# Two attention stacks with a semaphore each, and a transpose per tile between stages

**Trace summary.** The page is one execution under the profiler, slowest core; times in us unless marked ns, Lnnn a source line. Parts: engine busy times, 40 slices in busy tenths (PEclk is TensorE's granted clock), DMA queues, the critical chain, the costliest instruction groups (busy, mean ns, idle before and its releaser), DMA issues. The chain is left out here.

```text
span 832.1 us, 10805 instructions; the slowest of 8 cores (824.4 to 832.1 us)
## 1 busy us (share of the span) xinstructions
PE 647.6 (78%) x3649; PEld 386.4 (46%) x3649; DVE 527.6 (63%) x1437; ACT 356.2 (43%) x586; POOL 206.3 (25%) x289
## 2 busy tenths in 40 slices
PE   0999668999999996998896967996684506767975
PEld 0786354454455453776784542222352303433443
DVE  5466974778877776452685667872668478266622
ACT  1454355666666663332454321465223332222541
POOL 0200313444443341443841160000013104000000
PEclk9999778999999996999899885898696556566986
DMA  9100000000000000000300003000000000020000
GB/s 272 48 0 1 0 26 1 2 1 2 1 2 1 1 2 0 1 1 1 102 1 1 1 1 67 1 1 2 0 1 0 0 0 1 0 48 21 3 1 13
DMA packets 5503, 13.06 MB, mean 16 GB/s; under 512 B 1128, under 2 KB 4040, under 8 KB 5064
## 3 DMA queue, kind: packets, MB, share of 16 engines
q1 hardware_dynamic: 5016, 9.38, 4.1%
q10 hardware_dynamic: 432, 2.99, 1.3%
HBM read 9.25 MB, written 0.26 MB: 11 GB/s over the span
## 5 line engine op out<-in xcount | busy, mean ns | idle before, releaser
L1637 DVE TENSOR_REDUCE a_mx<-PS 128x1 f32<-128x512 f32 (+3 forms) x128 | 68.5, 584 | 28.8 <-PE PS L1467 17.2
L1577 ACT ACTIVATE a_Pb<-PS 128x1024 f32<-128x1024 f32 (+3 forms) x64 | 52.9, 865 | 67.5 <-PE PS L1502 35.3
L1887 PE MATMUL PS<-XT,W 128*128 128x512 f32 (+1 forms) x112 | 61.7, 663 | 0.0
L476 ACT ACTIVATE r_gates<-PS,W 128x256 f32<-128x256 f32 x96 | 41.0, 474 | 46.8 <-PE PS L433 44.7
L1465 PE MATMUL PS<-Ks,Qs 128*128 128x512 bf16 (+3 forms) x128 | 46.6, 417 | 13.3 <-DMA Ks<-a_kparts 9.5
L2220 DVE TENSOR_TENSOR XN<-XN,PS 128x1024 f32<-128x1024 f32 x32 | 38.7, 1211 | 20.5 <-ACT ms_xt L2032 17.9
L427 PE MATMUL PS<-XT,W 128*128 128x256 f32 x192 | 49.6, 396 | 1.6 <-DMA own_slot<-own 1.6
L433 PE MATMUL PS<-r_c,W 128*128 128x256 f32 x192 | 47.8, 386 | 0.0
L2039 ACT ACTIVATE XN<-PS 128x1024 f32<-128x1024 f32 x32 | 32.9, 1029 | 24.9 <-PE PS L1919 24.8
L427 PEld LDWEIGHTS PS<-XT,W 128*128 128x128 f32 x192 | 37.9, 199 | 7.6 <-DMA own_slot<-own 2.0
L1500 PE MATMUL PS<-Qs,Ks 128*128 128x512 bf16 (+3 forms) x128 | 35.9, 358 | 5.7 <-DMA Qs<-a_mT 4.9
(11 more groups left out here) (406 smaller groups left out, 1582.0 us busy)
## 6 DMA issues: line engine op xcount, KB each, us to landing
W<-w ACTq DMA_DIRECT2D x1, 1900.0 KB, 16.9
W<-w SPq DMA_DIRECT2D x1, 1900.0 KB, 20.7
WE<-e SPq DMA_DIRECT2D x1, 1536.0 KB, 11.0
Qs<-a_qparts SPq DMA_DIRECT2D x12, 112.0 KB
Ks<-a_kparts SPq DMA_DIRECT2D x12, 112.0 KB
X<-x SPq DMA_DIRECT2D x2, 512.0 KB, 7.6
X<-x ACTq DMA_DIRECT2D x2, 512.0 KB, 8.0
r_w_raw<-q SPq DMA_DIRECT2D x1, 560.0 KB, 7.9
```

The source lines that it names most:

```text
L476: act.activation(gates[:, h_, k, :], banks[3 * h_ + k][:, 0:HALF], fn, bias=w(b)).then_inc(gate_ready, 1)
L1577: act.activation(Pb[:, kt % 2, 2 * pair:2 * pair + 2, q0:N], PS[:, 2 * pair:2 * pair + 2, q0:N], ACT.Exp).then_inc(exped, 1)
L1637: take(kind, n, lambda bank: dve.tensor_reduce(mx[:, g % 2, qt * JH + j:qt * JH + j + 1], bank[:, 0:cols], AX_X, ALU.max))
L1887: pe.matmul(banks[6 + (7 * v + k) % 2][0:rows, :], env["W"][:, a:a + rows], XT[:, bass.ds(b * N, N)], start=True, stop=True).then_inc(p1_f ...
```

**Old kernel.**

| | before |
|---|---|
| time, median of 3 runs (lowest to highest) | 834.96 us (831.42 to 836.27) |
| the profiled execution, its own time | 833.91 us |
| its span on the slowest core | 832.1 us (cores 824.4 to 832.1) |
| TensorE busy | 647.6 us, 78% |
| VectorE busy | 527.6 us, 63% |
| ScalarE busy | 356.2 us, 43% |
| GpSimd busy | 206.3 us, 25% |
| mean granted TensorE clock, slowest core | 0.853 |
| idle of TensorE's matmuls ahead of L308 (the transposes between stages) | 37.9 us |
| idle of TensorE's matmuls ahead of L1465 (first scores), of it for `Ks<-a_kparts` | 13.3 us, 9.5 us |

**Reference program.**

```python
x = x + 0.5 * _L1_ffn_ref(_layernorm(x), ...)          # mixture of 16 experts
x = x + _L1_attn_ref(_layernorm(x), ..., pe)           # 16 heads of 8 dims, adds pe[:, :S] first
...
x = x + 0.5 * _L3_ffn_ref(_layernorm(x), ...)
x = x + _L3_attn_ref(_layernorm(x), ...)               # causal, 16 heads of 8 dims
x = x + 0.5 * _L3_ffn_ref(_layernorm(x), ...)

def _layernorm(x, axis=-1, eps=1e-05):
    m = jnp.mean(x, axis=axis, keepdims=True)
    v = jnp.var(x, axis=axis, keepdims=True)
    return (x - m) / jnp.sqrt(v + eps)

def _L1_attn_ref(x, ...):                              # after x = x + pe[:, :S]
    q, k, v = x @ wq + bq, x @ wk + bk, x @ wv + bv    # each split into 16 heads of 8
    attn = softmax(q @ k.T / sqrt(8))
    h = (attn @ v) @ wo + bo + x
    return layernorm(h) * gamma + beta
```

**Change tried.** Three edits. `norm_and_transpose`: GpSimd's share (never used where a core has 4 tiles) is dropped; each tile is transposed as soon as it is normalised, tiles 0 and 1 into bank 0, tiles 2 and 3 into bank 1; ScalarE copies the first bank's half, VectorE the second's; the position table is added tile by tile. `SETS` has three entries, heads 0 and 1, 2 to 5, 6 to 15; the same list cuts the bias loads (`QB`, 12 instead of 8 small transfers in the second recurrent step) and the copies that group the weights (`WQ`, 12 instead of 8 on ScalarE in the first mixture of experts). The stacking transfers become 12 for heads 2 to 5, issued as the parts come, then 12 for heads 6 to 15, each set with its own semaphore; the maxima of head 2 wait for the first, those of head 6 for the second.

```diff
--- before.py
+++ after.py
@@ -245,22 +245,18 @@
 
     nc, X, XN, XT, MV, w, banks = (env[k] for k in ("nc", "X", "XN", "XT", "MV", "w", "banks"))
     NT = env["NT"]
-    G = NT // TPG
     with ExitStack() as ctx:
         sb, sem = phase(nc, ctx, name)
         ve, sd, r0, t0, rstd = (sb(x, [P, NT]) for x in ("ve", "sd", "r0", "t0", "rstd"))
         small = sem("small")
         root_ready = sem("root")
         normed = sem("normed")
-        pool_normed = sem("pool_normed")
         transposed_ = sem("transposed")
         copied = sem("copied")
         posed = sem("posed")
         var = MV[:, :, 1:2].rearrange("p t o -> p (t o)")
         block = ctx.enter_context(nc.Block())
 
-        POOL_TILE = TPG - 1 if G > 1 else TPG
-
         def normalise(eng, t):
             return eng.tensor_scalar(XN[:, t, :], X[:, t, :], MV[:, t, 0:1], rstd[:, t:t + 1], ALU.subtract, ALU.mult)
 
@@ -268,22 +264,13 @@
         def _(dve):
             inverse_roots(dve, var, ve[:, :], sd[:, :], r0[:, :], t0[:, :], rstd[:, :], small, root_ready)
             for t in range(NT):
-                if t % TPG < POOL_TILE:
-                    normalise(dve, t).then_inc(posed if pe else normed, 1)
-                if pe and t % TPG == TPG - 1:
-                    dve.wait_ge(posed, (t + 1) // TPG * POOL_TILE)
-                    if POOL_TILE < TPG:
-                        dve.wait_ge(pool_normed, (t + 1) // TPG)
-                    dve.tensor_tensor(XN[:, t - 3:t + 1, :], XN[:, t - 3:t + 1, :],
-                                      w("pe").rearrange("p (t d) -> p t d", t=TPG), ALU.add).then_inc(normed, POOL_TILE)
-
-        @block.gpsimd
-        def _(pool):
-            if POOL_TILE == TPG:
-                return
-            pool.wait_ge(small, 5)
-            for t in range(POOL_TILE, NT, TPG):
-                normalise(pool, t).then_inc(pool_normed, 1)
+                normalise(dve, t).then_inc(posed if pe else normed, 1)
+                if pe:
+                    dve.wait_ge(posed, t + 1)
+                    dve.tensor_tensor(XN[:, t, :], XN[:, t, :], w("pe")[:, t * P:(t + 1) * P], ALU.add).then_inc(normed, 1)
+            if transposed:
+                dve.wait_ge(transposed_, 2)
+                dve.tensor_copy(XT[:, 2 * P:NT * P], banks[1][:, 0:2 * P]).then_inc(copied, 1)
 
         @block.scalar
         def _(act):
@@ -291,22 +278,17 @@
             if then:
                 prefetch_table(act, env, then)
             if transposed:
-                for g in range(G):
-                    act.wait_ge(transposed_, g + 1)
-                    act.activation(XT[:, g * N:(g + 1) * N], banks[g % 4][:, :], ACT.Copy).then_inc(copied, 1)
+                act.wait_ge(transposed_, 1)
+                act.activation(XT[:, 0:2 * P], banks[0][:, 0:2 * P], ACT.Copy).then_inc(copied, 1)
 
         @block.tensor
         def _(pe_):
             if transposed:
-                for g in range(G):
-                    pe_.wait_ge(normed, POOL_TILE * (g + 1))
-                    if POOL_TILE < TPG:
-                        pe_.wait_ge(pool_normed, g + 1)
-                    if g >= 4:
-                        pe_.wait_ge(copied, g - 3)
-                    for j in range(TPG):
-                        mm = pe_.transpose(banks[g % 4][:, j * P:(j + 1) * P], XN[:, g * TPG + j, :], w("ident"))
-                    mm.then_inc(transposed_, 1)
+                for t in range(NT):
+                    pe_.wait_ge(normed, t + 1)
+                    mm = pe_.transpose(banks[t // 2][:, t % 2 * P:(t % 2 + 1) * P], XN[:, t, :], w("ident"))
+                    if t % 2:
+                        mm.then_inc(transposed_, 1)
 
 
 def back_to_tokens(pe, w, bank, src):
@@ -1249,8 +1231,8 @@
 JH = AH // HG
 BIASES = ("bq1", "bk1", "bq3", "bk3")
 
-FIRST_HEADS = 2
-SETS = [(slice(0, HD * FIRST_HEADS), slice(0, FIRST_HEADS)), (slice(HD * FIRST_HEADS, P), slice(FIRST_HEADS, AH))]
+FIRST_HEADS, SECOND_HEADS = 2, 6
+SETS = [(slice(HD * a, HD * b), slice(a, b)) for a, b in ((0, FIRST_HEADS), (FIRST_HEADS, SECOND_HEADS), (SECOND_HEADS, AH))]
 BESIDE = [(pq, pk) for pq, n in Q_REPEATS for pk in range(n)]
 PLACES = [(side, part, h) for part in range(3) for side in range(2) for h in range(FIRST_HEADS)]
 TWO_MINUS_ONES = float(np.uint32(0xBF80BF80).view(np.float32))
@@ -1358,7 +1340,8 @@
         projected = sem("projected")
         q_step, k_step = sem("q_step"), sem("k_step")
         v_ready = sem("v_ready")
-        stacked, picked, placed, first_placed = sem("stacked"), sem("picked"), sem("placed"), sem("first_placed")
+        stacked = [sem(f"stacked{i}") for i in (1, 2)]
+        picked, placed, first_placed = sem("picked"), sem("placed"), sem("first_placed")
         full = sem("full")
         free = sem("free")
         split = sem("split")
@@ -1383,19 +1366,22 @@
 
         @block.sync
         def _(sp):
-            rows, heads = SETS[1]
-
-            def stack(parts, of, part, side):
+
+            def stack(i, parts, of, part, side):
+                rows, heads = SETS[i]
                 for at_row in range(len(beside)):
                     if beside[at_row][side] == part:
-                        sp.dma_start(of[at_row:P:ROW_STEP, heads, :], parts[rows, part, :]).then_inc(stacked, 16)
+                        sp.dma_start(of[at_row:P:ROW_STEP, heads, :], parts[rows, part, :]).then_inc(stacked[i - 1], 16)
 
             for part in range(3):
 
                 sp.wait_ge(q_step, (2, 4, 5)[part])
-                stack(qparts, Qs, part, 0)
+                stack(1, qparts, Qs, part, 0)
                 sp.wait_ge(k_step, (2, 4, 5)[part])
-                stack(kparts, Ks, part, 1)
+                stack(1, kparts, Ks, part, 1)
+            for part in range(3):
+                stack(2, qparts, Qs, part, 0)
+                stack(2, kparts, Ks, part, 1)
             for g in range(HG):
 
                 sp.wait_ge(free, RING[("mt", g)] + RB + 1)
@@ -1458,8 +1444,8 @@
                 if n < 3:
 
                     pe.wait_ge(placed, n + 1)
-                if n == 4 * FIRST_HEADS:
-                    pe.wait_ge(stacked, 16 * 2 * len(beside))
+                if n in (4 * FIRST_HEADS, 4 * SECOND_HEADS):
+                    pe.wait_ge(stacked[n // (4 * SECOND_HEADS)], 16 * 2 * len(beside))
 
                 def make(bank):
                     mm = pe.matmul(bank[:, 0:cols], Qs[:, h, qt * P:(qt + 1) * P], Ks[:, h, 0:cols], start=True, stop=not causal)
```

**Forecast.** Both edited places were taken to lie on the serial path of one core's tail, where no other work hides a wait. Stacking gains 7.2 us and normalisations 6.3: 835.0 - 7.2 - 6.3 = 821.5 us, range 816 to 827.5.

**After the run.** Run time went down by 1.5%.

The changed kernel took 821.47 us (median of 4 runs, 818.15 to 823.06) against 833.31 us for the kernel before on the same chip (median of 4, 831.42 to 836.27): a ratio of 0.985, 95% interval 0.9803 to 0.9896.

The account below looks back on a forecast made before the run.

Parts of the forecast that it names:

- The first 12 transfers land soon after their last issue: Stacking in attention: carrying 4 heads instead of 14, the first set should land near 511.5 us, so VectorE's wait nearly vanishes.
- What the waits give: 3.5 and 4.2 us: Wait ahead of head 2: removing it gains 3.5 us in the first attention and 4.2 us in the causal one.
- The second set lands before it is wanted, 0.5 us lost in all: Heads 6 on: the second set lands by 521 us, wanted near 522; at most 0.5 us comes back.
- Each normalisation gives 0.95 us, the one with the position table 0.6, sum 6.3 us: Between stages: the tail after the last normalisation falls from 1.81 to 0.85 us, in six of seven calls; 6.3 us in all.
- The way to a slower kernel: Both attentions: transfers cost by number, not bytes, so the 5.8 us lag doubles, giving 842 us; chance of slower 0.03.

**Why the prediction was right.**

The prediction was 821.5 us, and 821.47 us was measured; as a gain, 13.5 us was forecast and 11.8 us measured, and the two differences cancel in the time because the kernel before came out at 833.31 us and not at 835.0. The main cause of the gain is that head 2 no longer waits for all the stacked parts: between the eighth and the ninth maximum it was 5.0 us in the first attention and 4.8 us in the causal one (medians of 8 cores) and is 0.6 us in both, 8.6 us together. With that edit alone the gap was 0.6 us too; with the changed kernel made to wait for both sets at head 2, the attentions grew by 8.3 and 8.8 us. The other part is the shorter way from normalised to transposed tiles: alone it took 3.7 us off the second half (from the first of these normalisations to the end), and 6.0 us on another chip when it was added to the separate waits.

Step by step:

- **The first 12 transfers land soon after their last issue.** Predicted near 511.5 us; the matmul that needs them started at 510.78, 1.4 us after the last issue's end, against 5.8 us before. Each issue takes 0.6 us whether it moves 14 heads or 4; what shrank is the data queued behind the issues: before, the transfers moved 110 to 122 GB/s until 5 us behind the last issue, and now the first set passes at 55 GB/s. Right.
- **What the waits give: 3.5 and 4.2 us.** They gave 4.4 and 4.2 us. The first was read from one core, whose gap of 4.3 us was the smallest; the others had 4.7 to 5.4.
- **The second set lands before it is wanted, 0.5 us lost in all.** It lands 2.5 us behind its last issue, about 27 us into the first attention, and is wanted at 30.7; the maxima's small transfer took 2.14 us, as before. In the causal attention 0.9 to 1.7 us were to spare: the first maximum that needs the second set begins 26.8 us into the stage, and with one wait for both sets the first maximum behind that wait began at 25.1 to 25.9. Nothing was lost.
- **Each normalisation gives 0.95 us, the one with the position table 0.6, sum 6.3 us.** This term was mis-sized. `XT` is whole 0.81 us sooner in six calls and 0.29 us sooner in the seventh, sum 5.1 us: the copy on VectorE took 0.42 us and started 0.57 us after the last normalisation, 0.99 us where 0.85 was put; with the table, each tile's addition waits for its normalisation, and the last addition ends at 495.91, 2.43 us after the first normalisation began, where the block form took 1.90 us (493.31 to 495.21). Of the 5.1 us the kernel with that edit alone kept 3.7; where the other 1.4 went is not shown.
- **The clock was in no term.** In the first attention, short spells aside, it stays at 1.2 GHz from about 13.5 to about 34 us into the stage in both kernels, so maxima started sooner run longer at the lower level: from head 2's first maximum to the stage's end it took 69.9 us instead of 68.9, and about 1 us of the wait's gain was given back. In the causal stage the clock came back to 2.4 GHz at 17.3 us instead of 26 to 34 us, and the same stretch took 55.2 us instead of 56.9, 1.6 us gained on that chip; on another chip it took 57.4 us in the median, and nothing was gained. Keeping TensorE busy through the wait in the kernel before brought 2.3 us on two cores and 0.3 us in the median. Alone, the separate waits took 3.3 us off this stage and the shorter transposes 0.5; together they took 6.1 us on one chip and 4.6 on another. The clock comes back soonest with both edits; why it does is not shown.
- **The way to a slower kernel**, transfers that cost by their number: 24 transfers of the same bytes lagged 2.5 us behind their last issue, 12 had lagged 5.8. It did not happen.

The waits gave 1.4 us more than put (8.6 instead of 7.2), the normalisations 1.2 to 2.6 us less than 6.3, and the clock moved both ways. The mechanism was foreseen; that the time was met to 0.03 us is luck: such terms cancelled, and two medians of the same kernel before, 834.96 and 833.31 us, already differ by more.

**What to carry to other kernels.**

When a consumer takes its data in order, wait for the part it takes first: put that part at the front of the queue with a semaphore of its own, and compare the landing of the rest with the time it is wanted (here about 27 against 30.7 us into one stage, and 1 us or so to spare in the other). Read such a wait on all cores, since one core's gap was 0.7 us off the median. After removing a wait, look at the granted clock of the work behind it: work that starts sooner may run at the lower level, which gave back about 1 of 4.4 us here.

**What the runs showed of the hardware.**

Transfers from the SyncE queue: an issue took 0.59 to 0.67 us whether it moved 32, 80 or 112 rows of 1 KB. While more was issued than moved, the traffic was 110 to 122 GB/s. The lag from the last issue's end to the first use was 5.8 us for 12 transfers of 112 rows, 1.4 us for 12 of 32 rows, and 2.5 us for 12 of 80 rows behind those: it goes with the bytes (or rows of 1 KB) that pile up, not with the number of transfers. A rule of the Trainium skill, page "DMA: Bandwidth & Descriptors", section "Rules for kernel authors", says to issue transfers early and wait on their semaphores late. The trace agrees: the second set, issued by 516.96 us and awaited at 522.9, cost no wait.

TensorE's clock: with the same program on eight cores, the causal stage took 78.3 to 81.3 us before, the clock coming back to 2.4 GHz 26 us into the stage on some cores and 34 us on others. On the slowest core TensorE, busy for 0.54 of 4 us ahead of head 2, went on at 0.50. With ten matmuls filled in, it was at 1.00 by 20.5 us into the stage on all cores, but on four of the eight it fell again at 22.8 to 23.4 us, just as the wait ended, and on a fifth at 29.9 us. The Trainium skill, page "TensorE: Matmul & The Clock Gate", section "HAM oscillation — how this bites in real kernels", describes a kernel whose TensorE clock falls back at each wait for a transfer. The four falls at the end of the wait agree; in the kernel before, the clock was already low when the wait began. The same page, section "What's actually happening", says that how long a kernel's first matmuls run at the lower clock differs from run to run; here, in the middle of the kernel, the return to the upper clock differed between the cores of one run, 26 to 34 us into the stage. So a difference of 1 to 3 us in one stage of one chip can be the clock's alone: the ReLU step and the causal attention of the changed kernel took 16.4 + 73.7 = 90.1 us on one chip and 15.3 + 75.2 = 90.5 us on another.
